# W2 product of a sequence layer: three quarters of its columns in seven half-size products summed by adding transfers, and stored tiles fetched later

**Profiler page.** The page is one execution under the profiler, slowest core; times in us unless marked ns, Lnnn a source line. Parts: engine busy times, 40 slices in busy tenths (PEclk is TensorE's granted clock), DMA queues, the critical chain, the costliest instruction groups (busy, mean ns, idle before and its releaser), DMA issues.

```text
span 2035.8 us, 29054 instructions; the slowest of 8 cores (2031.9 to 2035.8 us)
## 1 busy us (share of the span) xinstructions
PE 1983.1 (97%) x9776; PEld 923.5 (45%) x9776; DVE 1155.9 (57%) x2106; ACT 401.5 (20%) x698; POOL 141.0 (7%) x270
## 2 busy tenths in 40 slices
PE   5999999999999999999999999999998999999999
PEld 2445445445445444444444444444443444444444
DVE  4556444345345446788898788888864662121221
ACT  4653104104104221222222222222211000000000
POOL 0001010010001001000000000000100110000000
PEclk8999999999999999999999999999998999999999
DMA  9725424344257846444444456544457875475661
GB/s 231 202 69 99 76 50 75 53 68 73 37 87 156 240 149 117 87 87 87 87 87 84 83 112 137 104 83 83 84 113 156 155 125 124 78 140 94 120 118 42
DMA packets 109151, 216.47 MB, mean 106 GB/s; under 512 B 58192, under 2 KB 58320, under 8 KB 104272
## 3 DMA queue, kind: packets, MB, share of 16 engines
q0 software_dynamic: 37920, 137.90, 39.1%
q1 hardware_dynamic: 71088, 76.71, 13.5%
HBM read 315.24 MB, written 23.07 MB: 166 GB/s over the span
## 4 chain that ended last, share of the span: by engine, by line
PE 94%; DMA 3%; ACT 1%; issue 1%; DVE 1%; SPq 0%; DVEq 0%; POOL 0%; ACTq 0%; POOLq 0%
PE sb L630 34%; PE pj L553 26%; PE pout L739 21%; PE pj L580 5%; PE pg L597 2%; PE pl L597 2%; PE pg L609 1%; DMA xa<-xr 1%; DMA wb<-w_t 1%; DMA raw<-w_t 1%; ACT xna L760 1%; PE ptr L538 1%; ACT preX L773 0%; PE pkv L488 0%; PE po L525 0%
## 5 line engine op out<-in xcount | busy, mean ns | idle before, releaser
L630 PE MATMUL sb<-actX,wst 128*128 128x512 bf16 x1392 | 319.5, 379 | 0.0
L739 PE MATMUL pout<-wsum,hid 128*128 128x512 bf16 x1024 | 284.2, 379 | 2.6 <-DVE wsum L1067 1.3
L739 PE MATMUL pout<-wdif,hid 128*128 128x512 bf16 x1024 | 283.8, 379 | 0.0
L630 PEld LDWEIGHTS sb<-actX,wst 128*128 128x128 bf16 x1392 | 136.2, 98 | 164.2
L1067 DVE TENSOR_TENSOR wsum<-raw 128x1024 bf16<-128x1024 bf16 x64 | 44.2, 690 | 251.9 <-PE pout L739 235.0
L739 PEld LDWEIGHTS pout<-wsum,hid 128*128 128x128 bf16 x1024 | 100.0, 98 | 123.9 <-issue 3.5
L739 PEld LDWEIGHTS pout<-wdif,hid 128*128 128x128 bf16 x1024 | 100.2, 98 | 120.8
L933 DVE TENSOR_TENSOR t<-pj,cosT 128x256 f32<-128x256 f32 x96 | 40.8, 425 | 176.2 <-ACT Kt L812 132.5
L553 PE MATMUL pj<-wA,preX 128*128 128x512 bf16 x512 | 118.0, 391 | 8.5 <-ACT preX L773 5.7
L553 PE MATMUL pj<-wB,actX 128*128 128x512 bf16 x512 | 115.7, 379 | 0.0
L553 PE MATMUL pj<-wB,preX 128*128 128x512 bf16 x512 | 115.6, 379 | 0.0
(11 more groups left out here) (115 smaller groups left out, 2252.6 us busy)
## 6 DMA issues: line engine op xcount, KB each, us to landing
wst<-w_t POOLq DMA_DIRECT2D x116, 512.0 KB, 8.2
raw<-w_t POOLq DMA_DIRECT2D x68, 512.0 KB, 6.8
xa<-xr SPq DMA_DIRECT2D x16, 1024.0 KB, 11.7
wA<-wk POOLq DMA_DIRECT2D x16, 512.0 KB, 13.1
wB<-wv POOLq DMA_DIRECT2D x16, 512.0 KB, 12.3
wC<-wq POOLq DMA_DIRECT2D x16, 512.0 KB, 20.9
xb<-xr SPq DMA_DIRECT2D x8, 1024.0 KB, 6.4
x_s<-xb SPq DMA_DIRECT2D x8, 1024.0 KB, 5.4
```

The lines of the kernel that those rows point to most:

```text
L630: mm = e.matmul(st_ring[n % 6][:, :], w[:, w0 + k * 128:w0 + (k + 1) * 128], xs[k], start=(k == 0), stop=(k == 7))
L739: mm = e.matmul(pout[t][:, :], hid[:, h0_ + t * 128:h0_ + (t + 1) * 128], w, start=(blk == 0 and j == 0), stop=(blk == 15 and j == 3))
```

**Starting point.**

| | us |
|---|---|
| time, median of 3 runs | 2037.34 |
| lowest, highest | 2036.82, 2038.05 |
| span of the profiled execution, slowest core | 2035.8 |
| PE busy | 1983.1 |
| DVE busy | 1155.9 |
| ACT busy | 401.5 |
| POOL busy | 141.0 |

**Task.**

```python
x = x + attn(layernorm(x))      # q, k, v, rotary, decayed linear attention, rms norm, @ Wo
h = layernorm(x)
hidden = silu(h @ W1.T) * (h @ W3.T)
hidden = fwht(hidden)           # Walsh-Hadamard over 8192, scaled by 1/sqrt(8192)
out = x + hidden @ W2.T
```

**Modification.** Columns 0 to 511 of the output are computed as before. The other 1536 are six blocks of 256. The hidden dimension is cut into four segments of 2048 rows. For a segment and a block, the 1024 tokens by 2048 rows by 256 columns are a product of matrices of 2 by 2 quarters, computed as seven products of quarters (512 tokens, 1024 rows, 128 columns) and sums of them: 24 rounds of seven products, each in one PSUM bank with 32 matmuls of 128 columns. The last butterfly level is folded into the sums of the hidden quarters. VectorE forms these sums for a segment (six operations a piece), ScalarE doubles one quarter, VectorE forms four weight quarters a round, and after the products seven sums of 128x512 in float32. Two transfers a round, issued by GpSimd with an adding operation, add 128x1024 float32 each to the output in memory, where the columns from 512 on of x were stored before. The hidden tiles of segments 1 to 3 all lie in memory by then and are loaded in 12 pieces of 1 MB. The 20 stored tiles are fetched back in pairs, the last pair first, after the transfers of particular W3 tiles have landed, and a block of the W2 stage waits only for its own tiles.

```diff
 W2_LOADS = ([("sum", u) for u in range(4)] + [("both", u) for u in range(4, 16)]
-            + [("difference", u) for u in range(4)] + [("both", u) for u in range(16, 64)])
+            + [("difference", u) for u in range(4)])
 RAW_SLOT = [n % 2 if n < 4 else n % 4 for n in range(len(W2_LOADS))]
 RAW_TIMES = [RAW_SLOT[:n + 1].count(RAW_SLOT[n]) for n in range(len(W2_LOADS))]
 DIFFERED_AT = {u: i + 1 for i, u in enumerate([u for what, u in W2_LOADS if what != "sum"])}
 
 
-def dif_slot(u):
-    return u if u < 16 else 15 - u % 16
-
-
-def block_of_sum(u):
-    return u // 2 if u < 16 else u
-
-
-def block_of_difference(u):
-    return 8 + (15 - u) // 2 if u < 16 else u
+DP = 512
+SEGS, PAIRS, BLOCKS = 4, 8, (D - DP) // 256
+ROUNDS = SEGS * BLOCKS
+SEG_QUADS = [[0, 1, 2, 3]] + [[15 - 4 * g - i for i in range(4)] for g in range(3)]
+PIECES = [q for quads in SEG_QUADS[1:] for q in quads]
+RESIDENT = [q for q in range(16) if 4 * q not in AWAY]
+ALSO_STORED = [4 * q + e for q in RESIDENT if q in PIECES for e in (0, 2)]
+ALSO_STORED.sort(key=COMPLETE_AT.get)
+
+
+FORMS = ("x1", "y1", "S2", "S4", "y2", "S3")
+FORM_OPS = len(FORMS)
+FORM_STEPS = [0, 5, 5, 5, 5, 4]
+
+
+PRODUCTS = (("x1", "B11"), ("y1", "B21"), ("S4", "B22"), ("S2", "T2"), ("S1", "T1"), ("S3", "T3"), ("y2", "T4"))
+FREED_BY_ADD = [None, 1, 4, 2, 6, 5, 7]
+
+
+def away_row(c):
+
+    q = c // 4
+    return 4 * PIECES.index(q) + 2 * (c % 2) + c % 4 // 2
...
-    w2_h = nc.dram_tensor("w2_t", [4, 16, 128, 2048], F32, kind="ExternalInput")
+    w2_h = nc.dram_tensor("w2_t", [16, 128, 2048], F32, kind="ExternalInput")
+    w2s_h = nc.dram_tensor("w2_s", [ROUNDS, 128, 4096], F32, kind="ExternalInput")
...
-    away_h = nc.dram_tensor("away_s", [128, N_AWAY * T], BF16, kind="Internal")
-    x1_h = nc.dram_tensor("x1_s", [8, 128, D], F32, kind="Internal")
+    away_h = nc.dram_tensor("away_s", [128, 4 * len(PIECES) * T], BF16, kind="Internal")
+    x1_h = nc.dram_tensor("x1_s", [8, 128, DP], F32, kind="Internal")
...
+    sums = place(0, *[(n, 512, F32) for n in ("c_1", "u_2", "u_3", "u_4")])
+    c_1, u_2, u_3, u_4 = sums
+    tb1, wr1, tb0 = place(8 * KB, ("tb1", 4096, BF16), ("wr1", 4096, BF16), ("tb0", 4096, BF16))
+    oa0, ob0, oa1, ob1 = place(32 * KB, *[(n, 1024, F32) for n in ("oa0", "ob0", "oa1", "ob1")])
+    (wr0,) = place(48 * KB, ("wr0", 4096, BF16))
+    wr, tb, oa, ob = [wr0, wr1], [tb0, tb1], [oa0, oa1], [ob0, ob1]
+    names = ("x1", "y1", "S1", "S2", "S4", "y2", "S3")
+    set_b = place(56 * KB, *[(f"fb_{n}", 4096, BF16) for n in names])
+    rb = place(112 * KB, *[(f"rb{i}", 4 * T, BF16) for i in range(3)])
+    set_a = place(140 * KB, *[(f"fa_{n}", 4096, BF16) for n in names[:5]])
+    set_a = set_a + place(188 * KB, *[(f"fa_{n}", 4096, BF16) for n in names[5:]])
+    forms = [dict(zip(names, set_a)), dict(zip(names, set_b))]
...
-            e.dma_start(out=x1_h.ap()[c], in_=xbl[c % 3][:, :]).then_inc(s(f"x1_stored{c % 3}"), 16)
+            e.dma_start(out=x1_h.ap()[c], in_=xbl[c % 3][:, 0:DP]).then_inc(s(f"x1_stored{c % 3}"), 16)
+            e.dma_start(out=out_h.ap()[c][:, DP:D], in_=xbl[c % 3][:, DP:D]).then_inc(s(f"x1_stored{c % 3}"), 16)
...
+        for c in ALSO_STORED:
+            e.wait_ge(s("butterflies"), COMPLETE_AT[c])
+            e.dma_start(out=away_h.ap()[:, away_row(c) * T:(away_row(c) + 1) * T],
+                        in_=hid[:, row(SLOT_OF[c])]).then_inc(s("evens_stored"), 16)
...
-        for i in range(0, N_AWAY, 4):
-            e.dma_start(out=hid[:, (BACK0 + i) * T:(BACK0 + i + 4) * T],
-                        in_=away_h.ap()[:, i * T:(i + 4) * T]).then_inc(s("came_back"), 16)
+        for k in range(N_AWAY // 2 - 1, -1, -1):
+            if k == N_AWAY // 2 - 1:
+                e.wait_ge(s("w3_landed1"), 16 * (whole(ST1 + 1) // 2 + 1))
+            if k == N_AWAY // 2 - 5:
+                e.wait_ge(s("w3_landed0"), 16 * (whole(ST1 + 2) // 2 + 1))
+            at = away_row(AWAY[2 * k])
+            e.dma_start(out=hid[:, (BACK0 + 2 * k) * T:(BACK0 + 2 * k + 2) * T],
+                        in_=away_h.ap()[:, at * T:(at + 2) * T]).then_inc(s(f"came_back{k // 2}"), 16)
         e.wait_ge(s("lin_mm"), whole(64))
-        for mb in range(4):
-            for t in range(8):
-                if mb:
-                    e.wait_ge(s(f"out_stored{t}"), 16 * mb)
-                e.dma_start(out=xo[t][:, :], in_=x1_h.ap()[t][:, mb * 512:(mb + 1) * 512]).then_inc(s(f"xo_landed{t}"), 16)
-            for t in range(8):
-                e.wait_ge(s("out_added"), mb * 8 + t + 1)
-                e.dma_start(out=out_h.ap()[t][:, mb * 512:(mb + 1) * 512], in_=xo[t][:, :]).then_inc(s(f"out_stored{t}"), 16)
         for t in range(8):
-            e.wait_ge(s(f"out_stored{t}"), 64)
+            e.dma_start(out=xo[t][:, :], in_=x1_h.ap()[t]).then_inc(s("xo_landed"), 16)
+        for q in PIECES:
+            e.wait_ge(s("butterflies"), GROUP_DONE.get(q, PAIRS_UPTO[63]))
+            for c in (4 * q + 1, 4 * q + 3):
+                e.dma_start(out=away_h.ap()[:, away_row(c) * T:(away_row(c) + 1) * T],
+                            in_=hid[:, row(SLOT_OF[c])]).then_inc(s("odds_stored"), 16)
+        for t in range(8):
+            e.wait_ge(s("out_added"), t + 1)
+            e.dma_start(out=out_h.ap()[t][:, 0:DP], in_=xo[t][:, :]).then_inc(s(f"out_stored{t // 2}"), 16)
+        e.wait_ge(s("out_mm"), 8)
+        e.wait_ge(s("evens_stored"), 16 * len(ALSO_STORED))
+        e.wait_ge(s("odds_stored"), 32 * len(PIECES))
+        e.wait_ge(s("formed0"), FORM_OPS * PAIRS)
+        e.wait_ge(s("doubled0"), PAIRS)
+        for k in range(len(PIECES)):
+            if k >= 3:
+                e.wait_ge(s("formed"), FORM_OPS * (k - 2))
+                e.wait_ge(s("doubled"), k - 2)
+            e.dma_start(out=rb[k % 3][:, :], in_=away_h.ap()[:, 4 * k * T:4 * (k + 1) * T]).then_inc(s(f"piece_landed{k % 3}"), 16)
+        for t in range(4):
+            e.wait_ge(s(f"out_stored{t}"), 32)
+        for par in range(2):
+            e.wait_ge(s(f"upper_added{par}"), 16 * ROUNDS // 2)
+            e.wait_ge(s(f"lower_added{par}"), 16 * ROUNDS // 2)
...
-                if mb == 0 and blk == 0:
-                    e.wait_ge(s("came_back"), 4 * N_AWAY)
-                    e.wait_ge(s("butterflies"), PAIRS_UPTO[63])
-                    e.wait_ge(s("gated"), whole(63))
-                    e.wait_ge(s("hid_evac"), 63)
...
+        for i in range(ROUNDS):
+            seg = i // BLOCKS
+            for j, (a, b) in enumerate(PRODUCTS):
+                n = 7 * i + j
+                if n < 8:
+                    e.wait_ge(s("out_added"), n + 1)
+                else:
+                    before, jj = (n - 8) // 7, (n - 8) % 7
+                    if jj:
+                        e.wait_ge(s("out_sum"), 7 * before + FREED_BY_ADD[jj])
                     else:
-                        e.wait_ge(s("w2_summed"), u + 1)
-                    w = wdif[dif_slot(u)] if odd else wsum[u % 4]
-                    for two in range(2):
-                        cells.append((SLOT_OF[4 * q + 2 * two + odd] * T, w[:, two * 512:(two + 1) * 512]))
-                if mb == 0 and blk == 0:
-                    e.wait_ge(s("came_back"), 4 * N_AWAY)
-                    e.wait_ge(s("butterflies"), PAIRS_UPTO[63])
-                    e.wait_ge(s("gated"), whole(63))
-                    e.wait_ge(s("hid_evac"), 63)
-                for i8 in range(8):
-                    t = (i8 + 4) % 8 if mb == 0 and blk == 0 else i8
-                    if mb == 0 and blk == 0 and i8 == 4:
-                        hadamard(63)
-                        e.wait_ge(s("hid_evac"), 64)
-                    if mb and blk == 0:
-                        e.wait_ge(s("out_added"), (mb - 1) * 8 + t + 1)
-                    for j, (h0_, w) in enumerate(cells):
-                        mm = e.matmul(pout[t][:, :], hid[:, h0_ + t * 128:h0_ + (t + 1) * 128], w,
-                                      start=(blk == 0 and j == 0), stop=(blk == 15 and j == 3))
-                    if blk == 15:
-                        mm.then_inc(s("out_mm"), 1)
-                    elif i8 == 7:
-                        mm.then_inc(s("block_mm"), 1)
+                        e.wait_ge(s("snapped"), before + 1)
+                if i % BLOCKS == 0:
+                    wait_form(e, seg, a)
+                if j == 0:
+                    e.wait_ge(s(f"w2s_landed{i % 2}"), 32 * (i // 2 + 1))
+                if b[0] == "T":
+                    e.wait_ge(s("w_formed"), 4 * i + int(b[1]))
+                    rhs, r0 = tb[i % 2], (int(b[1]) - 1) * 1024
+                else:
+                    rhs, r0 = wr[i % 2], ("B11", "B12", "B21", "B22").index(b) * 1024
+                lhs = forms[seg % 2][a]
+                for t in range(4):
+                    for k in range(PAIRS):
+                        mm = e.matmul(sb[n % 8][:, t * 128:(t + 1) * 128],
```

(252 more changed lines are left out.)

31 lines of the change are left out of this document (8 added, 23 removed).

**Predicted.** TensorE, busy all the time in the W2 stage, was taken as the bound, with DMA the weakest step. 2037 - 29 (matmuls) - 10 (fetch) + 5 (VectorE) + 4 (end) + 12 (DMA) = 2019, taken as 2018 us; range 1999 to 2056.

**Outcome.** The edit cost 0.79% of the run time.

The changed kernel takes 2052.98 us (median of 4 runs, 2051.88 to 2057.01) where the kernel before takes 2037.15 us: a ratio of 1.0079, with a 95% interval from 1.0064 to 1.0094. It is 16 us slower.

What follows compares the result with a forecast made beforehand.

Steps and rivals of the forecast that it cites:

- the price of DMA in the rounds: In the 24 rounds, 222 GB/s of weights, added output and stored tiles, with accumulating transfers unpriced, was put at 12 us lost.
- strongest rival: In the rounds, adding costs twice a plain transfer: about 15 us of DMA a round, 2055 us; slower had chance 0.37.
- The rate of the short matmuls: In the W2 stage's rounds, 5376 matmuls of 128 columns at 56 ns take 301 us; stage 440 to 411, 29 saved.
- The later fetch: Ahead of the W2 stage, fetching stored tiles later relieves TensorE's weight-transfer wait and slow matmuls behind it: 10 us back.
- VectorE: no loss at all: In six rounds of each of three segments, VectorE's 76 us against 75.5 us, before its waits, loses about 5 us.
- The end: After the last matmul, the last accumulating transfer adds some 4 us.

**Why the prediction missed the direction.**

**The main cause.** The kernel became slower because its 48 adding transfers cost the DMA engines far more than plain ones, so that W2 loads landed late in the rounds. With only these made plain writes of the same bytes, the kernel took 2009.27 us in place of 2052.98 (ratios to the kernel before 0.9850 and 1.0079), the W2 loads landed in 9.9 us in place of 16.7, and TensorE's waits for them fell from 33.5 us to none.

**The failed step: the price of DMA in the rounds.** The prediction saw that a round moves 222 GB/s and that no row priced an adding transfer, and put 12 us on all of it, with no working. This term of the sum was mis-sized: it measured 49 us. With plain writes and only three of the twelve 1 MB pieces of stored hidden tiles fetched, the rounds took 302.6 us, and in the changed kernel 351.9 us. Over whole runs the two differ by 2.7% of the time before (1.0079 less 0.9808), or 55 us. The two loads on the engines don't simply add up. Adding transfers cost 2.3% (47 us) when all twelve pieces are fetched and 1.4% (29 us) with three. The other nine pieces cost 1.3% (26 us) beside adding transfers, where the DMA share stayed at 1.1 with them or without, and 0.4% (9 us) beside plain writes, where they took it from 0.75 to 0.93 (1800 to 1900 us). So the same bytes cost more when the engines were already full.

**How dear adding is.** At the end of the rounds, where no loads run beside them, the adding transfers took 7.3 us of all 16 engines for a MB (71.4% of 16 us for 1.57 MB) and the plain writes 2.9 (27.4% of 22 us for 2.10 MB): two and a half times. W2 loads took 6.0 us for a MB in the kernel before (44.0% of 200 us for 14.67 MB) and stored pieces 3.4 in the changed one (13.3% of 240 us for 9.44 MB). From these prices a round that fetches a piece's share asks an estimated 16.3 us of the engines with adding transfers and 11.7 with plain writes, where TensorE needs 12.6. Measured were 15.1 us for each of the first 18 rounds of the changed kernel; packets overlap, so the engines' summed time was 1.09 times the time that passed.

The prediction's strongest rival had taken twice a plain transfer, 15 us a round and 2055 us, and that was in substance what happened. Its price of two was too low, and the overlap of packets, which it left out, made up for it; that its 2055 us came so near to 2053 is in part luck. The Trainium skill, "DMA: Bandwidth & Descriptors", section "Rules for kernel authors", says that an accumulating transfer reads its destination and writes it later. The measured price fits a second pass over the bytes, but no run separates the reading from the adding.

**A long wait costs its length and a slow restart.** TensorE's share of this was not in the sum. On the slowest core of the changed kernel six of the eleven waits for a W2 load lasted 3.0 to 4.9 us, and the 32 matmuls behind each took 2.9 to 3.6 us where a product takes 1.95; the five waits of up to 1.9 us were followed by one of 1.95. In the 17 us around a wait of 4.71 us the granted clock was 0.90, a mixture of the 1.2 and 2.4 GHz levels. From 1690 to 2040 us TensorE was busy 311.9 us for less than 301 us of work at full clock, so some 11 us of the loss are slow matmuls and the other 38 idle time.

**The rate of the short matmuls: right.** The step of 56 ns for a matmul of 128 columns with a weight load of its own was read from groups of eight, and it held for 2403 in a row: 134.34 us, 55.9 ns each. The Trainium skill, "TensorE: Matmul & The Clock Gate", section "Back-to-back issue gap", gives 81 ns for such a stream; this trace differs, and the measurement decides. The stage before took 444.5 us (1586.6 to 2031.1); with plain writes and three pieces it took 419.8 us (1574.1 to 1993.9). So 25 us were saved where 29 were forecast: the rounds took the 301 us of the forecast and 1.6 more, the first 512 matmuls 117 us and not 110, and the stage before 444.5 and not 440.

**The later fetch: right, somewhat under.** 10 us were forecast. Done alone in the kernel before it took the time to 2023.49 us, ratio 0.9926, 15 us. TensorE's wait of 10.1 us for a W1 transfer and the slow 32 matmuls behind it both vanished, and the W2 stage gave none of it back (444.8 us for 444.5).

**VectorE: no loss at all.** 5 us were forecast, from 1.25 us for an operation of 2048 elements. The operations have 1024 elements and took 682 to 689 ns. In the rounds TensorE shows no wait for VectorE, not even with the DMA relieved: its gaps end with a W2 load or lie in the middle of a product.

**The end.** 4 us were forecast for the last adding transfer; from the last matmul to the end it was 8.3 us in place of 4.7, so 3.6. With plain writes it was 5.4.

**The sum as measured**, by the slowest cores' traces: -13.1 us for the fetch, -24.7 for the matmuls, +49.3 for the rounds held up by DMA, +3.6 at the end, together +15.1; the spans differ by 14.5 us (2050.3 and 2035.8). The forecast had -10, -29, +12 and +4, and +5 for VectorE.

**What stays open.** With the same bytes added to rows of 4 and 2 KB in place of 1 KB, in less than half the packets, the kernel was slower still, 2073.67 us. This rules out the short rows as the cause. Why it was slower isn't known: the queue's time for a MB did not change, but gaps of TensorE that no transfer or engine ended rose from 4.4 to 18.6 us on the slowest core. Nor is it known why the early fetch, put back into the changed kernel, raised the waits in the rounds from 33.5 to 46.8 us; it cost 21 us (15 to 26), which the noise does not part from the 15 us (11 to 19) gained by the later fetch alone. A third buffer for the W2 loads, so that they are issued earlier, was not tried.

**What to carry to other kernels.**

Before work moves from PSUM sums to adding transfers, add up the DMA engines' time in the stage that gets them: here an added MB cost about 7 us of all 16 engines, against 3 for a written one, and the saving on TensorE (25 us) was lost twice over. When the sum comes near the stage's length and no row prices one term, the forecast should stand on the side of the overload. A transfer that TensorE doesn't need yet should be issued after those it waits for: that alone was worth 0.7% here.

**What the runs showed of the hardware.**

An adding transfer of 512 KB landed in 15.5 to 20.1 us where a plain one in the same place took 6.5 to 7.5, and its issue on GpSimd took 1.3 us where the plain one's took 0.77. At the end, with no loads beside them, it was 5.7 to 6.2 us against 3.4. Of rows of 1 KB the plain writes made packets of some 4 KB and the adding ones packets of some 1 KB. With 4 and 2 KB rows the issue fell to 0.98 us and the queue's packets by more than half, but its time for a MB stayed at 7.0 us: the cost went with the bytes.
